# Earlier projections, query copies on GpSimd's queue and a halved first key split in a two-layer decoder

### What is the reference?

```python
def _L0_xattn_ref(x, cond, Wq, bq, Wkv, bkv, Wp, bp):      # part 2: quantised cross-attention
    q = (x @ Wq + bq).reshape(1, B * N, H, hd)
    kv = (cond @ Wkv + bkv).reshape(1, -1, 2, H, hd)
    ...
    q = _fq_sym(q, axis=-1)          # 8-bit steps per head and row
    k = _fq_sym(k, axis=-1)
    v = _fq_sym(v, axis=2)
    attn = softmax(einsum('bhqd,bhkd->bhqk', q, k))
    attn = _fq_unsigned(attn, axis=-1)
    out = einsum('bhqk,bhkd->bhqd', attn, v)
    return out @ Wp + bp

def _L1_xattn_ref(hidden_states, memory_tokens, memory_mask, norm_w, wq, wk, wv, wo, wg):   # part 5
    x = rmsnorm(hidden_states, norm_w)
    q, k, v = ...                    # x @ wq.T, memory_tokens @ wk.T, memory_tokens @ wv.T, by heads
    attn = einsum('blhd,bmhd->bhlm', q, k) * scale
    attn = softmax(where(memory_mask, attn, -inf))
    out = einsum('bhlm,bmhd->blhd', attn, v) @ wo.T
    return sigmoid(x @ wg.T) * out
```

### What does the change do?

In the quantised attention, the first head's keys are split and transposed in two halves of eight tiles, each begun when its tiles are rounded. The query replicas are made and sent for transposing ahead of that. The second key buffer moves to other addresses, and the two 2 MB loads of ff_a and ff_b are issued after unit 16 of the loop instead of ahead of it. In the second cross-attention, the three projections of the next group are issued at steps 2 and 5 of the group's first head and step 0 of its second (before: step 6, then steps 1 and 4), and their splits at steps 4 and 7, and 2 (before: in the same steps as the projections). GpSimd's queue issues the three query-stack copies of each head, SyncE's keeps the three of the keys. The rest merges semaphores into shared counters and moves some buffers and a small negation.

```diff
-        CA_PROJ = {(0, 6): 0, (1, 1): 1, (1, 4): 2}
+        CA_PROJ = {(0, 2): 0, (0, 5): 1, (1, 0): 2}
+        CA_SPLIT = {(0, 4): 0, (0, 7): 1, (1, 2): 2}
...
-            turn_k(0)
+            for half in range(2):
+                sp.wait_ge(qa_kt_made, half + 1)
+                sp.dma_start_transpose(qa_ka[:, 0, half * 8:(half + 1) * 8, :],
+                                       qa_kt[0][:, half * 8:(half + 1) * 8, :, :].rearrange("p t a b -> p (t a b)")
+                                       ).then_inc(qa_ka_in[0], 16)
...
-                for i, (qpart, kpart) in enumerate(((0, 0), (1, 0), (0, 1))):
+                for i, kpart in enumerate((0, 0, 1)):
                     o = slice(i * HD, (i + 1) * HD)
                     sp.dma_start(ca_ks[o, j, :].bitcast(F32), ca_kp[r, kpart, :].bitcast(F32)).then_inc(ca_stack[j], 16)
-                    sp.dma_start(ca_qs[o, j, :].bitcast(F32), ca_qp[r, qpart, :].bitcast(F32)).then_inc(ca_stack[j], 16)
...
-                    pe.wait_ge(ca_stack[j], 96 * (u // 4 + 1))
+                    pe.wait_ge(ca_stack[j], 48 * (u // 4 + 1))
+                    pe.wait_ge(ca_qstack[j], 48 * (u // 4 + 1))
...
+            v.tensor_scalar(qa_nsq[:, :, :], qa_sq[:, :, :], -1.0, None, ALU.mult).then_inc(qa_ints, 1)
...
-                        if (h % 4, i) in CA_PROJ and u // 4 + 1 < UNITS // 4:
-                            ca_split_low(3 * (u // 4 + 1) + CA_PROJ[h % 4, i])
+                        if (h % 4, i) in CA_SPLIT and u // 4 + 1 < UNITS // 4:
+                            ca_split_low(3 * (u // 4 + 1) + CA_SPLIT[h % 4, i])
...
-            act.dma_start(ff_a[:, :, :], dram["ff_a"]).then_inc(ff_load, 16)
-            act.dma_start(ff_b[:, :, :], dram["ff_b"]).then_inc(ff_load, 16)
...
+                if n == 2 * TT:
+                    act.dma_start(ff_a[:, :, :], dram["ff_a"]).then_inc(ff_load, 16)
+                    act.dma_start(ff_b[:, :, :], dram["ff_b"]).then_inc(ff_load, 16)
...
-                    for q in ca_stack:
-                        act.wait_ge(q, 96 * g)
+                    for q in ca_stack + ca_qstack:
+                        act.wait_ge(q, 48 * g)
...
-                        if (h % 4, k) in CA_PROJ and u // 4 + 1 < UNITS // 4:
-                            ca_split_high(3 * (u // 4 + 1) + CA_PROJ[h % 4, k])
+                        if (h % 4, k) in CA_SPLIT and u // 4 + 1 < UNITS // 4:
+                            ca_split_high(3 * (u // 4 + 1) + CA_SPLIT[h % 4, k])
...
-            pool.wait_ge(qa_ints, 1)
-            pool.wait_ge(qa_k, KT)
-            g.memset(qa_qrep[:, :, 3, :], 0.0)
-            g.memset(qa_kt[:, :, :, 3, :], 0.0)
...
+            def split_k(h, i, tiles):
+
+                ints = qa_kint[:, tiles, h, :]
+                scale = qa_sk[:, tiles, h].unsqueeze(2).broadcast_to([P, tiles.stop - tiles.start, HD])
+                high, mid, low = (qa_kt[h % 2][:, tiles, j, :] for j in range(3))
+                t1, t2 = qa_t1[:, tiles, :], qa_t2[:, tiles, :]
...
-                    g.tensor_tensor(low, qa_t2[:, :, :], mid, ALU.subtract).then_inc(qa_kt_made, 1)
+                    g.tensor_tensor(low, t2, mid, ALU.subtract).then_inc(qa_kt_made, tiles.stop // 8 - tiles.start // 8)
...
+            pool.wait_ge(qa_qint_made, TT)
+            pool.wait_ge(qa_v_q, FT)
+            g.memset(qa_qrep[:, :, 3, :], 0.0)
+            g.memset(qa_kt[0][:, :, 3, :], 0.0)
             repeat_q(0)
-            for i in range(5):
-                split_k(0, i)
+            for half in range(2):
+                pool.wait_ge(qa_kint_made, 8 * (half + 1))
+                for i in range(5):
+                    split_k(0, i, slice(half * 8, half * 8 + 8))
+            pool.wait_ge(qa_k, KT)
+            g.memset(qa_kt[1][:, :, 3, :], 0.0)
             repeat_q(1)
             for i in range(5):
-                split_k(1, i)
+                split_k(1, i, slice(0, KT))
...
+            for u in range(UNITS):
+                g4, j = u // 4, u % 4
+                pool.wait_ge(ca_low, 3 * (g4 + 1))
+                if u >= 4:
+                    pool.wait_ge(ca_st, CE * (u - 3))
+                r = slice(j * HD, (j + 1) * HD)
+                for i, qpart in enumerate((0, 1, 0)):
+                    o = slice(i * HD, (i + 1) * HD)
+                    pool.dma_start(ca_qs[o, j, :].bitcast(F32), ca_qp[r, qpart, :].bitcast(F32)).then_inc(ca_qstack[j], 16)
```

More of the change, by code:

```diff
@@ L88, in decoder_program @@
         var_made, std_made = sem("var_made"), sem("std_made")
-        x_normed = [sem(f"x_normed{i}") for i in range(SUB)]
-        x_turned = [sem(f"x_turned{i}") if i not in (3, 6) else None for i in range(SUB)]
-        xf_made = [sem(f"xf_made{i}") if i not in (3, 6) else None for i in range(SUB)]
+        x_normed, x_turned, xf_made = sem("x_normed"), sem("x_turned"), sem("xf_made")
+        normed_at = [TT * i for i in range(SUB)]
+        turned_at = [0, TT, 2 * TT, None, 3 * TT, 4 * TT]
         bias_in = [sem(f"bias_in{i}") if i not in (3, 4, 5, 6) else None for i in range(SUB)]
@@ L103, in pe_turn_x @@
             for t in range(TT):
-                pe.wait_ge(x_normed[i], t + 1)
+                pe.wait_ge(x_normed, normed_at[i] + t + 1)
                 if t >= 2:
-                    pe.wait_ge(xf_made[i], t - 1)
+                    pe.wait_ge(xf_made, turned_at[i] + t - 1)
                 for f in range(FT):
@@ L109, in pe_turn_x @@
                                               src[:, t, f * P:(f + 1) * P], ident[:, :])
-                ins.then_inc(x_turned[i], 1)
+                ins.then_inc(x_turned, 1)
         def act_copy_x(act, i):
             for t in range(TT):
-                act.wait_ge(x_turned[i], t + 1)
+                act.wait_ge(x_turned, turned_at[i] + t + 1)
                 nc.scalar.copy(x_feat[:, :, t * P:(t + 1) * P],
                                bank(XT0 + t % 2).rearrange("p (f t) -> p f t", f=FT)
-                               ).then_inc(xf_made[i], 1)
+                               ).then_inc(xf_made, 1)
         def act_std(act, i):
@@ L183, in decoder_program @@
         qa_words = at("qa_words", R + 60, [P, 3, KT // 2, P], U16)
-        qa_os = at("qa_os", R + 66, [P, 512])
-        qa_rzrep = at("qa_rzrep", R + 68, [P, 2, TB, HD])
+        qa_os = at("qa_os", WA + 24, [P, 512])
+        qa_rzrep = at("qa_rzrep", WA + 26, [P, 2, TB, HD])
         qa_qrep = at("qa_qrep", R + 70, [P, TT, 4, HD], BF16)
@@ L194, in decoder_program @@
         qa_rt = at("qa_rt", WA, [P, 3, KT, 2 * P], BF16)
-        qa_kt = at("qa_kt", WA + 24, [P, 2, KT, 4, HD], BF16)
+        qa_kt = [at("qa_kt0", R + 66, [P, KT, 4, HD], BF16), at("qa_kt1", WA + 28, [P, KT, 4, HD], BF16)]
         qa_t1 = at("qa_t1", BC, [P, KT, HD])
@@ L216, in decoder_program @@
         qa_v_q, qa_vt, qa_v_made = sem("qa_v_q"), sem("qa_vt"), sem("qa_v_made")
+        qa_kint_made, qa_qint_made = sem("qa_kint_made"), sem("qa_qint_made")
         qa_ints, qa_kt_made, qa_qrep_made = sem("qa_ints"), sem("qa_kt_made"), sem("qa_qrep_made")
@@ L322, in decoder_program @@
         ca_stack = [sem(f"ca_stack{j}") for j in range(4)]
+        ca_qstack = [sem(f"ca_qstack{j}") for j in range(4)]
         ca_masked = sem("ca_masked")
@@ L432, in turn_k @@
             def turn_k(h):
-                sp.wait_ge(qa_kt_made, h + 1)
+                sp.wait_ge(qa_kt_made, 2 * (h + 1))
                 if h >= 2:
@@ L437, in turn_k @@
                     sp.wait_ge(qa_late, TT * (h - 1))
-                sp.dma_start_transpose(qa_ka[:, h % 2, :, :], qa_kt[:, h % 2, :, :, :].rearrange("p t a b -> p (t a b)")
+                sp.dma_start_transpose(qa_ka[:, h % 2, :, :], qa_kt[h % 2][:, :, :, :].rearrange("p t a b -> p (t a b)")
                                        ).then_inc(qa_ka_in[h % 2], 16)
             turn_q(0)
-            turn_k(0)
+            for half in range(2):
[3 more added lines that the diff above has]
+                                       ).then_inc(qa_ka_in[0], 16)
             for n in range(QT):
@@ L484, in _ @@
                 r = slice(j * HD, (j + 1) * HD)
-                for i, (qpart, kpart) in enumerate(((0, 0), (1, 0), (0, 1))):
+                for i, kpart in enumerate((0, 0, 1)):
                     o = slice(i * HD, (i + 1) * HD)
                     sp.dma_start(ca_ks[o, j, :].bitcast(F32), ca_kp[r, kpart, :].bitcast(F32)).then_inc(ca_stack[j], 16)
-                    sp.dma_start(ca_qs[o, j, :].bitcast(F32), ca_qp[r, qpart, :].bitcast(F32)).then_inc(ca_stack[j], 16)
-            for q in ca_stack:
-                sp.wait_ge(q, 96 * UNITS // 4)
+            for q in ca_stack + ca_qstack:
+                sp.wait_ge(q, 48 * UNITS // 4)
             sp.wait_ge(ca_proj, 3 * UNITS // 4)
@@ L505, in _ @@
             for t in range(TT):
-                sp.wait_ge(x_normed[6], t + 1)
+                sp.wait_ge(x_normed, normed_at[6] + t + 1)
                 sp.dma_start(out[t * P:(t + 1) * P, :], x_tok[:, t, :]).then_inc(out_done, 16)
```

(58 more changed lines are left out.)

### Where does the old version spend its time?

How to read it: one execution, slowest core, us unless ns; L and a number is a source line. 1 busy time by engine, 2 the same in 40 slices (tenths; PEclk the granted TensorE clock), 3 DMA queues, 4 the chain that set the end, 5 groups by cost and what they waited for, 6 DMA issues and landing times.

```text
span 2072.5 us, 20885 instructions
## 1 busy us (share of the span) xinstructions
PE 1730.8 (84%) x6864; PEld 885.8 (43%) x6864; DVE 1216.7 (59%) x2631; ACT 923.2 (45%) x1783; POOL 409.7 (20%) x298
## 2 busy tenths in 40 slices
PE   7999989994676677677899877887879888689997
PEld 3466644431333333333444333333334333255885
DVE  1377755594778788776555373455652455433555
ACT  0177720104767677676111231544532555614552
POOL 1000010005767677764200010000000000003000
PEclk9999999995989899889999987989989999979999
DMA  7133320005544444442300101112110111120001
GB/s 290 30 71 74 72 81 0 0 0 142 103 81 107 97 102 87 102 102 57 113 0 0 66 6 46 35 46 75 44 26 0 46 46 40 51 119 1 1 1 41
DMA packets 209338, 124.49 MB, mean 60 GB/s; under 512 B 192848, under 2 KB 192976, under 8 KB 206416
## 3 DMA queue, kind: packets, MB, share of 16 engines
q1 hardware_dynamic: 208944, 118.97, 22.5%
q10 hardware_dynamic: 288, 4.19, 0.6%
HBM read 43.43 MB, written 2.10 MB: 22 GB/s over the span
## 4 chain that ended last, share of the span: by engine, by line
PE 55%; DVE 17%; issue 8%; ACT 6%; POOL 5%; DMA 5%; SPq 3%; POOLq 0%; DVEq 0%; ACTq 0%
PE psum L518 33%; PE psum L803 5%; PE psum L575 4%; POOL qa_rt L1640 3%; PE psum L792 3%; DMA qa_words<-qa_r 2%; ACT qa_r L1412 2%; PE psum L774 2%; PE psum L555 2%; DVE qa_mx L1071 2%; PE psum L564 2%; PE psum L627 1%; DVE ca_rz L1257 1%; PE psum L674 1%; DVE x_tok L933 1%
## 5 line engine op out<-in xcount | busy, mean ns | idle before, releaser
L1412 ACT ACTIVATE qa_r<-psum,qa_nb,qa_sq 128x1024 uint8<-128x1024 f32 (+1 forms) x299 | 320.4, 1076 | 127.4 <-DVE qa_nb L1078 127.0
L627 PE MATMUL psum<-qa_ka,qa_qa 96*128 96x512 bf16 x512 | 171.5, 423 | 130.9 <-ACT qa_r L1412 112.8
L1640 POOL CAST qa_rt<-qa_words 128x2048 bf16<-128x2048 uint8 x128 | 242.3, 1893 | 145.8 <-DMA qa_words<-qa_r 119.1
L1220 DVE TENSOR_REDUCE ca_mx<-psum 128x1 f32<-128x512 f32 x256 | 169.0, 687 | 163.3 <-PE psum L774 161.4
L1065 DVE TENSOR_REDUCE qa_mx<-psum 128x1 f32<-128x1024 f32 x128 | 156.2, 1220 | 19.3 <-PE psum L627 19.0
L774 PE MATMUL psum<-ca_ks,ca_qs 97*128 97x512 f32 x256 | 114.6, 452 | 49.1 <-DMA ca_qs<-ca_qp 32.5
L664 PE MATMUL psum<-qa_rt,qa_v 128*32 128x256 bf16 x1024 | 146.2, 291 | 0.0
L1676 POOL TENSOR_TENSOR me_wgl<-me_wg,me_wgh 128x2048 fp32r<-128x2048 f32 x2 | 9.0, 4503 | 668.3 <-ACT me_wgh L1572 668.3
L792 PE MATMUL psum<-ca_qs,ca_ks 99*128 99x512 f32 x256 | 123.7, 485 | 19.8 <-ACT ca_e_hi L1549 16.7
L627 PEld LDWEIGHTS psum<-qa_ka,qa_qa 96*128 96x128 bf16 x512 | 31.3, 99 | 222.8 <-ACT qa_r L1412 167.5
L1549 ACT ACTIVATE ca_e_lo<-psum 128x512 f32<-128x512 f32 x128 | 73.1, 595 | 117.5 <-PE psum L792 115.5
(11 more groups left out here) (248 smaller groups left out, 3201.2 us busy)
## 6 DMA issues: line engine op xcount, KB each, us to landing
ca_ks<-ca_kp SPq DMA_DIRECT2D x96, 128.0 KB, 2.3
ca_qs<-ca_qp SPq DMA_DIRECT2D x96, 64.0 KB, 2.0
sa_qs<-sa_high SPq DMA_DIRECT2D x32, 128.0 KB, 2.3
sa_ks<-sa_high SPq DMA_DIRECT2D x32, 128.0 KB, 2.3
qa_ctx<-in_ctx SPq DMA_DIRECT2D x1, 4096.0 KB, 13.6
ca_ctx<-in_ctx SPq DMA_DIRECT2D x2, 2048.0 KB, 10.3
me_w<-in_me_w SPq DMA_DIRECT2D x2, 2048.0 KB, 9.1
x_feat<-in_x_feat SPq DMA_DIRECT2D x2, 1024.0 KB, 8.0
```

The costliest lines, as they stand in the source:

```text
L627: return mm(bank(b), qa_qa[0:3 * HD, h % 2, t, :], qa_ka[0:3 * HD, h % 2, k * 4:k * 4 + 4, :].rearrange("p a b -> p (a b)"), start=True, s ...
L1220: v.tensor_reduce(ca_mx[:, i // 2, i % 2:i % 2 + 1], bank(n % 2), AX_X, ALU.max).then_inc(ca_max, 1)
L1412: return s.activation(qa_r[:, n % 3, key:key + keys], scores, ACT.Exp, bias=qa_nb[:, h % 2, t:t + 1], scale=qa_sq[:, t, h:h + 1], accum_ou ...
L1640: g.tensor_copy(qa_rt[:, p % 3, :, n % 2 * P:(n % 2 + 1) * P].rearrange("p (b j) q -> p b j q", j=2), qa_words[:, n % 3, :, :].bitcast(U8) ...
```

### How long did it take before?

| what | value |
|---|---|
| time, median of three runs | 2067.82 us (2061.62 to 2068.18) |
| profiled execution, its own time | 2074.42 us |
| its span | 2072.5 us |
| TensorE busy | 1730.8 us (84%) |
| VectorE, ScalarE, GpSimd busy | 1216.7, 923.2, 409.7 us |
| granted TensorE clock, mean of full speed | 0.929 |
| one 4 MB load (the context), issue to landing | 13.6 us |
| a 64 KB query-stack copy and a 128 KB key-stack copy, median issue to landing | 2.0 and 2.3 us (96 each) |

### What was expected?

Two places were taken to set the sum: the quantised attention's start and the second cross-attention's hand-over between groups of four heads. 2067.8 - 12 + 5 - 43 = about 2018 us, range 1998 to 2046.

### What happened to the run time?

Slower: a run takes 1.3% more time than it did.

The changed kernel takes 2097.52 us (median of 4 runs, 2094.16 to 2099.76) against 2068.0 us before: ratio 1.0129, 95% interval 1.0102 to 1.0156. It is 1.3% slower; 2.4% faster was forecast. The profiled execution took 2095.99 us, its span is 2094.2 us.

What follows compares the result with a forecast made beforehand.

Steps and rivals of the forecast that it cites:

- The wait for the split: Second cross-attention: a projection may wait for the split of the one before, some 1.5 us per group, 10 us lost.
- The hand-over between groups: Second cross-attention, between groups of four heads: waits of 4.6 us plus about 3 us slow clock removed, 7 x 7.6 = 53 us.
- the slow clock: TensorE at half speed for a while after each hand-over: about 3 us each time, counted as gain.
- The second queue: Hand-over: two queues and earlier splitting remove nearly all waiting; if GpSimd issues slowly, each waits about 2 us longer than now.
- The start of the quantised attention: Earlier queries and keys, halved split and moved weight load: 12 us gained, 5 us given back in the loop.
- The first maximum: Start of the quantised attention: VectorE's first score maximum near 477 us instead of 489.68, 12 us gained.
- The load in the loop: The 4 MB feed-forward weight load, moved into the attention loop, competes with the word transposes: 5 us lost.

### Why was the prediction wrong?

**The main cause.** The change put each split of a projection (its division into a high and a low part) two steps behind the projection and one step ahead of the next projection, which uses the same PSUM bank. TensorE then stood at that next projection until ScalarE and VectorE had emptied the bank: about 2.9 and 2.1 us in each of five groups of four heads, 28.1 us in all. With the split put back into the step of its projection, and nothing else altered, the kernel took 2068.66 us instead of 2097.52.

Two terms of the sum failed. The wait for the split, put at 10 us, cost 28.9. The hand-over between groups, put at 53 us gained, gained nothing: with the wait for the split repaired the kernel took 2068.66 us, and with the steps and queue of before 2064.82. Together they are 76 of the 80 us between 2018 and 2097.52, and the second is the larger.

**The first step that failed: "a projection may now wait for the split of the one before, some 1.5 us per group, 10 us".** The wait was seen, its size was not. In a full group it is 5.0 us in the two waits themselves. Behind them the granted clock of TensorE was 0.68 and 0.70 instead of 1.00 (1.00 is 2.4 GHz, 0.50 is 1.2), so that the projections took 5.40 and 5.26 us instead of 3.60, another 3.5 us. This adds up to 8.5 us in such a group, against 1.5. Taking the late split out gave back 28.9 us, 4.1 for each of the seven groups, and not all of it: the first group of a batch has a single wait of 1.6 us, and in the others a wait for VectorE in the second head grew, as told below. The order that makes the wait could be read before: the split at that step stands behind two copies of the head before in ScalarE's order (0.6 us each). So could the clock: the kernel before showed slow matmuls behind its wait at the hand-over. I counted the slow clock on the wait that was removed, and left it out on the one that was added. The Trainium skill says of this clock (TensorE: Matmul & The Clock Gate, Part 1, "What's actually happening") that "the default state is throttled, and activity releases the throttle". The trace agrees: 1.00 before the 2.89 us wait, a mean of 0.68 over the projection after it, 1.00 over the value block that follows.

**The second step that failed: the hand-over between groups, 7 x 7.6 = 53 us forecast, none gained.** The step took TensorE's idle time at one wait, and the slow clock behind it, as gain. Moving the projections did remove that wait, the one for the stack copies, 32.5 us in all. With the split repaired, the third head of a group fell from 14.7 to 10.0 us. But the second head now holds one projection, at its first step, where two had stood among VectorE's work there, eight score maxima and the four-piece normalisation of the group before. TensorE's wait for the score maxima rose from 5.6 to 21.0 us in all, and behind it the clock fell again: a value block took 3.61 us instead of 1.94, at 0.53. That head took 18.5 us with one projection, against 16.9 with two; and the first, with two, 17.4 against 13.1 with one. The stretch from the first score to the last took 524.3 us against 526.2: the wait had turned into another one. With that normalisation left out, the same schedule took 2041.4 us, 0.983 of the time before instead of 0.998, and the stretch 496.1 us; on the old schedule leaving it out shortened the stretch by 4.6 us only. So the idle time at the hand-over was no gain by itself: VectorE in the second head was next. Even without the normalisation the early schedule is 19 us shorter in the stretch than the old one (496.1 against 515.1 us), as much as the wait for the copies fell (23.7 to 5.0), and not 53.

**The second queue.** Issuing the query copies from GpSimd was expected to take part in the gain, and as a danger if slow. No run shows it as either. With early projections and late splits the kernel took 2098.23 us with all copies on one queue, 2097.52 with two. On the old steps the wait at the hand-over was 28.4 us with two queues and 30.4 with one, and 32.5 in the kernel before, also with one: a difference within the scatter of single traces. The Trainium skill (Trainium Kernel Development and Optimization, Key Constraints) says that "issuing from several engines concurrently only saves the sequencer's issue time". The traces do not speak against it: with two queues the copies landed later, 3.1 and 3.5 us after their issue instead of 2.0 and 2.3 (query and key copies, medians, old steps).

**The start of the quantised attention.** The net was right: 7 us forecast, 5.8 us measured with the start changed alone (2064.82 us against 2071.4). The mechanism was right too, and both terms were too small. The first maximum came 13.8 us earlier (12 forecast): 4.3 us because GpSimd's split ended earlier, and 9.4 because the last copy took 2.8 us instead of 12.2 beside the 4 MB load. The load in the loop (5 forecast) held the words of one unit up, so that GpSimd waited 14.13 us once and 13.1 us of the lead were gone. Some of it came back: with the start changed alone the first cast was 13.2 us early and the whole kernel 5.8 us faster, so that some 7 us were lost on the way, an estimate that holds the scatter of the loop too. That both errors nearly cancelled is luck.

### What carries over to other kernels?

Where a buffer has one copy, the distance that counts runs from its emptying to its next use: moving the use earlier and the emptying later takes from both ends. The engine that needs the buffer then waits for all that stands ahead of the emptying in the other engine's order, here two copies of 0.6 us. A wait on TensorE is to be counted with the slow clock that the profile shows behind such waits, whether it is removed or added. Before counting the idle time at one wait as gain, add up each engine's work head by head under the new order, since work that leaves a head may have been what hid another engine there.

### What was not expected of the hardware?

Behind waits of 2.13 and 2.89 us TensorE did the next eight matmuls at a mean granted clock of 0.70 and 0.68, so that 5.0 us of waits brought 3.5 us of slower projections. Behind waits of 0.48, 1.15 and 1.09 us with a few matmuls between them, in the run with the split put back, it did eight matmuls at 0.53. A transposed copy between on-chip buffers took 16.3 us beside a 4 MB load from another queue, about as long as the load's later half (15.2 us); the same copy without the load landed in 2.8 us. In the loop after, beside the moved load, the slowest transposed copy of the words took 15.4 us to land, against at most 4.3 in the kernel before.
